# Reordering loads, casts and divisions ahead of and inside the attention output projection

## What was changed

The buffers of the output projection are laid out anew over the stacks. The loads of x for chunks 0 and 1 move ahead, and those of the output for chunks 2 and 3 behind the last load of denominators. ScalarE takes over the cast of the output weights (`WH`) and the casts of chunks 0 and 1 from VectorE, and in the loop over chunks it does `hi(n + 2)` ahead of `root(n)`. GpSimd takes over `divide(2)`. VectorE does `lo(n + 2)` at the end of chunk n, where it did `lo(n + 1)` inside chunk n.

```diff
--- before.py
+++ after.py
@@ -533,11 +533,12 @@
         WL = mem.stack("a_wo_lo", 0, 1, 0, [P, KT, C], F32R)
         BR, BT, BIAS = (mem.stack(f"a_bias{i}", 0, 1, TILE + i * C, [P, C], dt) for i, dt in enumerate((F32, F32R, F32R)))
         ONER, ONE = (mem.stack(f"a_one_rows{i}", 0, 1, TILE + 3 * C + i * P, [P, P], dt) for i, dt in enumerate((F32, F32R)))
-        OT, RB = ([mem.stack(f"a_{name}{u}", 1 + u, 0, i * TILE, [P, KT, CH]) for u in range(2)]
-                  for i, name in enumerate(("o", "recs_spread")))
-        OH, OL = ([mem.stack(f"a_o_{name}{u}", 1 + u, 1, i * TILE, [P, KT, CH], F32R) for u in range(2)]
-                  for i, name in enumerate(("hi", "lo")))
-        X, X1 = ([mem.stack(f"a_x{name}{u}", 3, i, u * TILE, [P, TT, C]) for u in range(2)] for i, name in enumerate(("", "_sum")))
+        OT = [mem.stack("a_o0", 1, 0, 0, [P, KT, CH]), mem.stack("a_o1", 2, 0, TILE, [P, KT, CH])]
+        RB = [mem.stack("a_recs_spread0", 1, 0, TILE, [P, KT, CH]), mem.stack("a_recs_spread1", 2, 1, 0, [P, KT, CH])]
+        X = [mem.stack("a_x0", 1, 1, 0, [P, TT, C]), mem.stack("a_x1", 2, 1, TILE, [P, TT, C])]
+        OH = [mem.stack("a_o_hi0", 1, 1, TILE, [P, KT, CH], F32R), mem.stack("a_o_hi1", 3, 0, 0, [P, KT, CH], F32R)]
+        OL = [mem.stack("a_o_lo0", 2, 0, 0, [P, KT, CH], F32R), mem.stack("a_o_lo1", 3, 0, TILE, [P, KT, CH], F32R)]
+        X1 = [mem.stack(f"a_x1_sum{u}", 3, 1, u * TILE, [P, TT, C]) for u in range(2)]
         XN = F.x
         ST, MV, LN = s.sb("stats", [P, TT, 6]), s.sb("mean_var", [P, TT, 2]), s.sb("ln", [P, 6, TT])
         NM = [mem.rest(f"a_neg_mean{u}", 992 + 8 * u, [P, TT]) for u in range(2)]
@@ -680,14 +681,7 @@
                     load_wo()
                 if i in (NGRP - 3, NGRP - 2):
                     load_o(i - NGRP + 3)
-                if i == NGRP - 2:
-                    sp.wait_ge(olo, 1)
-                    load_o(2)
-                if i == NGRP - 1:
-                    for n in range(2):
-                        load_x(n)
-                    sp.wait_ge(olo, 2)
-                    load_o(3)
+                    load_x(i - NGRP + 3)
                 store(i, 2)
                 store(i, 3)
                 if i >= G and i % G == 0:
@@ -696,11 +690,13 @@
                     sp.wait_ge(pvdone, NKT * (i + 1))
                     load_values(i + NVG)
             load_dens(BATCH - 1)
+            sp.wait_ge(olo, 1)
+            load_o(2)
             for cell, clip in ((F.cx, clip_x), (F.ch, clip_down)):
                 sp.dma_start(cell[:], clip.partition_broadcast(P)).then_inc(ldk, 16)
             for n in range(NCH):
                 u = n % 2
-                if 0 < n and n + 3 < NCH:
+                if n + 3 < NCH:
                     if n == 2:
                         store_recs(BATCH - 1)
                     sp.wait_ge(olo, n + 2)
@@ -779,6 +775,7 @@
                     for r in (0, DH):
                         pool.memset(ONER[r:r + 1], 1.0).then_inc(bset, 1)
                     pool.wait_ge(bset, 4)
+            divide(2)
             for n in range(NCH):
                 norm(n)
                 if n + 3 < NCH:
@@ -834,17 +831,20 @@
                             act.wait_ge(pvdone, NKT * (i + 1))
                         out_copy(3, TB, tfree, i)
                     if i == FOLDED and kt == 1:
+                        act.wait_ge(ldw, 16)
+                        act.activation(WH, RAW, ACT.Copy).then_inc(whi, 1)
                         act.wait_ge(ldb, 32)
                         act.wait_ge(bset, 4)
                         act.activation(BIAS[0:1], BR[0:1], ACT.Copy).then_inc(bhi, 1)
-                    if i == FOLDED and kt == 2:
                         act.activation(BT[DH:DH + 1], BR[DH:DH + 1], ACT.Copy).then_inc(bhi, 1)
-                    if i == FOLDED and kt == 3:
                         act.activation(ONE, ONER, ACT.Copy).then_inc(onec, 1)
+                    if i == FOLDED + 1 and kt == 4:
+                        hi(0)
+            hi(1)
             for n in range(NCH):
-                root(n)
                 if n + 2 < NCH:
                     hi(n + 2)
+                root(n)
             act.wait_ge(ldk, 32)
             act.activation(F.cx[:], F.cx[:], ACT.Sigmoid).then_inc(sig, 1)
             act.activation(F.ch[:], F.ch[:], ACT.Sigmoid).then_inc(sig, 1)
@@ -919,8 +919,6 @@
                     dve.tensor_tensor(X1[u][:, t, :], BK[:, TT * u + t, :], X[u][:, t, :], ALU.add).then_inc(free, 1)
                     dve.wait_ge(free, TT * n + t + 1)
                     op = dve.bn_stats(ST[:, t, :], X1[u][:, t, :])
-                    if t == 0 and n and n + 1 < NCH:
-                        lo(n + 1)
                 op.then_inc(chain, 1)
                 dve.wait_ge(chain, at + 1)
                 for t in range(TT):
@@ -932,6 +930,8 @@
                 dve.wait_ge(lnr, n + 1)
                 dve.tensor_copy(K.nm2[:, TT * n:TT * (n + 1)], NM[u][:, :])
                 dve.tensor_copy(K.rs2[:, TT * n:TT * (n + 1)], RS[u][:, :]).then_inc(kept, 1)
+                if n + 2 < NCH:
+                    lo(n + 2)
 
             def chunk_largest(n):
                 for t in range(TT):
@@ -954,18 +954,14 @@
                             largest(i + 2, k)
                     if i > G and i % G == 1 and kt == 2:
                         invert(i // G - 1)
-            dve.wait_ge(ldw, 16)
-            dve.tensor_copy(WH, RAW).then_inc(whi, 1)
             dve.wait_ge(whi, 1)
             dve.tensor_tensor(WL, RAW, f32(WH), ALU.subtract).then_inc(wsplit, 1)
             dve.wait_ge(bhi, 2)
             dve.tensor_tensor(BIAS[DH:DH + 1], BR[DH:DH + 1], f32(BT[DH:DH + 1]), ALU.subtract).then_inc(blo, 1)
+            divide(0)
+            divide(1)
             for n in range(2):
-                divide(n)
-                dve.wait_ge(odiv, n + 1)
-                dve.tensor_copy(OH[n], OT[n]).then_inc(ohi, 1)
                 lo(n)
-            divide(2)
             for n in range(NCH):
                 chunk(n)
                 if n == 1:
```

## The program it belongs to

```python
x = x + xattn(layernorm(x), ctx_1024, Wq, bq, Wk, bk, Wv, bv, Wo, bo)   # "trinity" mask
x = x + ffn(layernorm(x), clip_x, clip_down, w_gate, w_up, w_down)      # I = 1408, fake-quantised to 8 bits

def xattn(q, kv, ...):
    qh, kh, vh = heads(q @ Wq + bq), heads(kv @ Wk + bk), heads(kv @ Wv + bv)
    attn = softmax(where(mask, qh @ kh.T * scale, -inf))
    return merge(attn @ vh) @ Wo + bo

def ffn(x, ...):
    xq = act_fake_quant(x, clip_x)              # scale from max(abs(x)) of the whole tensor
    h = act_fake_quant(silu(xq @ gate.T) * (xq @ up.T), clip_down)
    return h @ down.T
```

## The kernel as it stood

| what | before |
|---|---|
| median of 3 runs (lowest to highest) | 1136.51 us (1135.34 to 1139.15) |
| the profiled execution, its span | 1136.51 us, 1134.7 us |
| TensorE (PE) busy | 1045.5 us, 92% |
| VectorE (DVE) busy | 776.3 us, 68% |
| GpSimd (POOL) busy | 641.8 us, 57% |
| ScalarE (ACT) busy | 506.0 us, 45% |
| busy in 770 to 850 us: PE, DVE, ACT, POOL | 79.44, 70.57, 10.64, 48.67 us |
| TensorE waiting for `a_o_lo`, 700 to 880 us | 3.9 us in 2 waits, the longest 3.3 us |
| TensorE waiting for the scale of the next stage, 700 to 880 us | 11.4 us, 1 wait |

### One profiled run, no edit

One profiled execution on the slowest core, in us unless ns is written; L12 is line 12 of the kernel. 1 busy time (PEld: TensorE's weight loads), 2 busy tenths in 40 slices (PEclk: granted clock), 3 DMA queues, 4 the chain that ended last, 5 costly groups with the idle time before them and its releaser, 6 DMA issues. The chain is left out here.

```text
span 1134.7 us, 18220 instructions
## 1 busy us (share of the span) xinstructions
PE 1045.5 (92%) x6527; PEld 702.8 (62%) x6550; DVE 776.3 (68%) x1355; ACT 506.0 (45%) x879; POOL 641.8 (57%) x346
## 2 busy tenths in 40 slices
PE   5999999999809999999999999989994899998998
PEld 4888888888706656666666666547873444443343
DVE  5664466645409767777777777877998577877785
ACT  3322222212200667766666766661210565553552
POOL 2434553345450789998999999983763113100463
PEclk8999999999955999999999999999998899999899
DMA  5977687765689897999999883378987363100976
GB/s 199 329 247 220 241 274 248 249 213 191 202 176 190 176 232 157 197 203 212 181 213 209 188 192 113 98 199 252 310 242 250 98 241 112 37 1 1 343 231 222
DMA packets 134324, 223.86 MB, mean 197 GB/s; under 512 B 29672, under 2 KB 60136, under 8 KB 132778
## 3 DMA queue, kind: packets, MB, share of 16 engines
q1 hardware_dynamic: 134250, 222.89, 71.1%
HBM read 137.65 MB, written 80.62 MB: 192 GB/s over the span
## 5 line engine op out<-in xcount | busy, mean ns | idle before, releaser
L803 ACT ACTIVATE a_probs<-a_banks 128x512 f32<-128x512 f32 (+2 forms) x512 | 233.4, 535 | 129.6 <-PE a_banks L1020 101.2
L737 POOL TENSOR_TENSOR a_pair_sums<-a_probs,a_probs 128x2048 f32<-128x2048 f32 x48 | 223.6, 4658 | 58.9 <-ACT a_probs L803 51.4
L875 DVE TENSOR_REDUCE a_max<-a_banks 128x2 f32<-128x512 f32 x192 | 123.0, 684 | 53.2 <-PE a_banks L991 52.9
L1020 PE MATMUL a_banks<-a_queries,a_keys 97*128 97x512 f32 x384 | 146.2, 424 | 5.4 <-ACT a_probs L803 3.8
L996 PE MATMUL a_banks<-a_keys,a_queries 96*128 96x512 f32 (+1 forms) x256 | 114.8, 462 | 2.8 <-DVE a_max_parts L875 2.8
L991 PE MATMUL a_banks<-a_keys,a_queries 96*128 96x256 f32 x384 | 85.9, 318 | 32.9 <-DMA a_queries<-q_split 32.8
L871 DVE CUSTOM_DVE_ANT_0 a_masked_scores<-a_banks,kept_mask 128x384 f32<-128x384 f32 (+1 forms) x128 | 79.5, 621 | 47.4 <-PE a_banks L996 47.2
L875 DVE TENSOR_REDUCE a_max_parts<-a_banks 128x1 f32<-128x512 f32 x128 | 87.8, 686 | 24.6 <-PE a_banks L996 20.7
L991 PEld LDWEIGHTS a_banks<-a_keys,a_queries 96*128 96x128 f32 x384 | 69.9, 204 | 55.0 <-DMA a_queries<-q_split 33.5
L225 POOL TENSOR_SCALAR p_x<-p_x,p_neg_mean,p_rstd 128x512 f32<-128x512 f32 x32 | 28.2, 895 | 124.1 <-DVE p_rstd L330 124.1
L1393 POOL TENSOR_TENSOR d_out<-d_out,f_x 128x512 f32<-128x512 f32 x28 | 42.6, 1548 | 97.0 <-DVE d_out L1421 97.0
(11 more groups left out here) (174 smaller groups left out, 2212.9 us busy)
## 6 DMA issues: line engine op xcount, KB each, us to landing
a_keys<-k_split SPq DMA_DIRECT2D x48, 512.0 KB, 8.0
a_queries<-q_split SPq DMA_DIRECT2D x48, 512.0 KB, 14.1
f_x<-x_scratch SPq DMA_DIRECT2D x14, 1024.0 KB, 7.5
p_c<-in_ctx_dram SPq DMA_DIRECT2D x8, 1024.0 KB, 8.8
p_x<-in_x_dram SPq DMA_DIRECT2D x8, 1024.0 KB, 11.0
v_scratch<-p_v_stage SPq DMA_DIRECT2D x16, 512.0 KB, 9.2
k_split<-p_stage_hi SPq DMA_DIRECT2D x16, 512.0 KB, 4.2
k_split<-p_stage_lo SPq DMA_DIRECT2D x16, 512.0 KB, 5.2
```

Of the source, the lines that this page charges most:

```text
L737: pool.tensor_tensor(PP[u % 2], PR[2 * c % 4], PR[(2 * c + 1) % 4], ALU.add).then_inc(paired, 1)
L803: act.activation(PR[kt % 4][:, j, 0:w], STB[:, n % NST, 0:w], ACT.Exp, scale=SCALE).then_inc(edone, 1)
L875: dve.tensor_reduce(out, src, AX.X, ALU.max).then_inc(wfree, 1)
L1020: op = pe.matmul(out.rearrange("p (c t) -> p c t", t=SIT), keys, q, start=True, stop=True)
```

## On the chip

The edit cost 0.93% of the run time.

| | median | lowest to highest |
|---|---|---|
| before | 1136.34 us (5 runs) | 1135.34 to 1139.15 us |
| after | 1147.26 us (5 runs) | 1144.36 to 1151.24 us |

The ratio is 1.0093, with a 95% interval of 1.0068 to 1.0118: the change costs about 11 us. The profiled execution of the kernel after took 1151.39 us, so its trace shows about 4 us more loss than the median.

What follows compares the result with a forecast made beforehand. With TensorE nearly always busy in the eight output-projection chunks, delivery of low parts by other engines and DMA was taken to bound it: +9 (chunk 5's normalisation) +2 (late loads) -1 (start), about +10 us, 1146.5 us, range 1137 to 1155.

Steps and rivals of the forecast that it cites:

- The late load: Chunk 2's load, behind the denominators' load: issued at 775, 12 us, landing at 787; chunk 0's normalisation at about 795.
- The start: Ahead of the chunks: three casts off VectorE gain about 1 us; casts that ScalarE takes over may cost that much.
- The loop: Inside the chunks: normalise, divide, cast, root chain closes, 13.0 us per chunk against about 11.8 us of matmuls.
- the 2 us for late loads: Inside the chunks: loads of 14 us and more under full traffic delay the loop directly, 2 us more.

## Afterwards

### Why the prediction was right in its time and only in part in its cause

**The time.** 1146.5 us was forecast, with a range of 1137 to 1155 us and slower at 0.77; 1147.26 us was measured, 1.0093 of before. The main cause of the loss is two things that hold up the output projection at its start: the load of the output for chunk 2, which the change moves behind the last load of denominators, and the block of casts that it puts on ScalarE in front of attention's exponentials. With both put back (and chunk 0 split early on VectorE again, which the early load needs) and all else of the change kept, the kernel took 1135.05 us, 0.9988 of before (0.9962 to 1.0015). With only the cast of the output weights back on VectorE and the small casts spread over three slots again it took 1144.06 us; with only the load early again, and chunk 0 split early, 1141.30 us.

**The late load: right in kind, oversized, and on time by luck.** The prediction had the load for chunk 2 issued near 775 us, landed near 787, and chunk 0's normalisation at 795. The trace has 775.73, 787.28 and 796.47. But it put 12 us on the load where the load is worth 7.7 us of the trace (from the first projection matmul to chunk 0's normalisation: 23.3 us against 15.6); the other 5.6 us came from the late start. The issue near 775 us was met only because the whole start was late: with the casts put back the same load was issued at 768.17 and its division started at 779.81. Put into the kernel before alone, the late load cost 3.6 us (1.0032, interval 1.0005 to 1.0060). In the changed kernel the cast stands ahead of the root, and VectorE waited up to 8.0 us for a root that was ready to run, 1.28 us of them for a table load that the prediction did not count. With the root ahead of the cast again, the first projection matmul was followed by chunk 0's normalisation after 20.0 us in place of 23.3, so 3.3 of the 7.7 us are of the late load and the new order together. That the late load costs more of the whole time in the changed kernel (5.8 us came back with it early) than alone (3.6) is not shown, as the intervals overlap.

**The start: the step that failed.** The prediction counted 1 us of gain ahead of the chunks for the casts taken off VectorE, and let those on ScalarE cost that much at most. In the trace the first projection matmul is 5.6 us later. ScalarE's exponentials are what TensorE waits for in that stretch; 3.4 us of casts in one block made TensorE idle for 3.59 us, and the granted clock then stayed at 0.50 for more than 10 us, so that groups of matmuls of 0.66 us took 1.10 us. Without the block the clock stayed at 1.00 and the first projection matmul came at 765.59 us, 2.0 us earlier than before. Counted from the first load of the attention output, the first projection matmul came after 59.1 to 59.7 us in the three kernels with the block, and after 52.2 to 54.2 us in the five without. So taking work off VectorE may have gained something there, but the block in the wrong place outweighs it. The prediction had named the wait itself, exponentials and GpSimd's masks; in the kernel before TensorE waits there for nothing else. What it missed is that casts ahead of these exponentials make TensorE idle, and that the lower clock follows.

**The loop: right in its mechanism and length, of little weight as a cause.** Normalise, divide, cast, root: 13.0 us were forecast, 12.9 us were measured. The prediction held it against the 11.8 us of a chunk's matmuls. That was the wrong yardstick: the five periods before were 67.6 us together, 13.5 us each, as the loads landed late, and five rounds of 13.0 us are less than that, 65.0. By its own numbers the loop alone added nothing. In the changed kernel the five took 70.4 us, 2.8 us more. Turning the order back took 2.3 us off the median (1144.98 us; 3.6 by the ratio), with an interval that overlaps that of the changed kernel; the order alone, in the kernel before, gave 1139.80 us, which its interval (0.9996 to 1.0052) does not tell from nothing; and with the loop in force but the two other things put back the whole lost nothing.

**Why the loop cost so little.** The kernel before had much of it already, without a semaphore. GpSimd's division and a tiny VectorE instruction of the chain, 128x4, in the timelines of the kernel before:

```profile
844.68 4.60 POOL L758 TENSOR_TENSOR a_o<-a_o,a_recs_spread 128x2048 f32<-128x2048 f32 x1 [4.21 <-DMA a_recs_spread<-reciprocals]
...
845.85 3.45 DVE L930 TENSOR_SCALAR a_neg_mean<-a_mean_var 128x4 f32<-128x4 f32 x1
...
861.23 0.17 DVE L930 TENSOR_SCALAR a_neg_mean<-a_mean_var 128x4 f32<-128x4 f32 x1
```

The instruction on VectorE takes 0.17 us in the undisturbed case (861.23), and 3.45 us where GpSimd's division is running; it ends at 849.30, and the division at 849.28. So the root of that chunk stood behind a division anyway; so did the root of the chunk before it, whose instruction took 2.63 us and ended with a division as well. In the changed kernel with the root turned back ahead of the cast, the same instruction of chunk 0 took 4.58 us and ended with the division too. The Trainium skill's page "SBUF — State Buffer", section "Who interferes with whom", says that a `tensor_scalar` of VectorE can take the port pair that it shares with GpSimd, and that whoever issues second is blocked for the whole instruction; the two end times agree with that. What the new order adds is the cast's 1.9 us behind the division.

**The sum.** That about 10 us were forecast and 10.9 measured is in part luck. In the trace the load was overpriced (12 for 7.7 us), and two terms were priced too low: the start (-1 for +5.6) and the five rounds with their late loads (-0.6, which is 65.0 less 67.6 and the 2 us for late loads, for +2.8). Together that makes 16.1 us in the trace up to the next stage, where the forecast has 10. The medians are below the trace: the profiled execution lost 14.9 us of span, the median 10.9 us. Which stretch varies between executions the single profile can't tell.

**What stays open.** The parts are not additive to the microsecond: the single undoings give 4.1 and 5.8 us by their ratios, the two together 11.9 us, and each interval is some 3 us wide either side. The new layout of buffers, the early loads of x and the low part at the end of a chunk were not run alone. Together with the new order and the late load for chunk 3 they cost nothing that can be measured, but a small cost of the order may be hidden there behind a gain of the others. Nor was the large cast of the block (1.90 us) parted from the three small ones.

### What to carry to other kernels

A moved instruction is priced at its new place, by who waits for that engine there, not by the engine's busy share: here casts went from an engine for which TensorE did not wait to the one that fed it, and the idle gap of 3.6 us brought the lower clock with it; with the large cast left where it was and the small ones spread, both were gone. An instruction that waits for a load should not stand in program order ahead of one that is ready and on the path. A new dependency loop is to be compared with the measured period that the stage has already, not with the matmuls: here 12.9 us looked long beside 11.8 us of matmuls, and were short beside 13.5 us.

### What the runs showed of the hardware

A gap of 3.59 us on TensorE was followed by more than 10 us at a granted clock of 0.50, although it was nearly always busy in them: the first projection matmul came 7.6 us later with the block of casts (773.16 us) than without (765.59 us), twice the gap. And the same VectorE instruction had very different times: a cast of 128x2048 took 5.54 us beside GpSimd's addition and 1.54 us with GpSimd idle for most of it, a 1x512 subtraction 4.93 us and 0.68 us, and a 128x4 operation up to 4.58 us for 0.17 us.
